# Mamba stage: the drive product on VectorE straight from PSUM, and one scan over two batches

**Profiler page.** One profiled execution on the slowest core, in us unless ns is written; L12 is line 12 of the kernel. 1 busy time (PEld: TensorE's weight loads), 2 busy tenths in 40 slices (PEclk: granted clock), 3 DMA queues, 4 the chain that ended last, 5 costly groups with the idle time before them and its releaser, 6 DMA issues. The chain is left out here.

```text
span 1693.9 us, 19367 instructions
## 1 busy us (share of the span) xinstructions
PE 1028.9 (61%) x6896; PEld 712.1 (42%) x6896; DVE 988.7 (58%) x2121; ACT 487.6 (29%) x1056; POOL 409.5 (24%) x378
## 2 busy tenths in 40 slices
PE   6455478674467875361755557867546788526176
PEld 3222336453245562151642233655434547215074
DVE  3469444475454628788546945447545461777854
ACT  0244112131132113436324411212213121442632
POOL 6024100102230004645202400010224000464420
PEclk9979577686585866555576967768758585755557
DMA  8100000000000000000000000000000000000000
GB/s 147 40 1 1 0 1 1 1 2 1 0 1 1 1 0 1 0 1 0 1 8 2 0 0 1 1 1 2 2 0 1 1 1 0 1 0 1 0 1 5
DMA packets 22615, 9.60 MB, mean 6 GB/s; under 512 B 20261, under 2 KB 21994, under 8 KB 22420
## 3 DMA queue, kind: packets, MB, share of 16 engines
q1 hardware_dynamic: 20980, 8.20, 2.5%
q0 software_dynamic: 1536, 0.12, 0.1%
HBM read 7.98 MB, written 0.34 MB: 5 GB/s over the span
## 5 line engine op out<-in xcount | busy, mean ns | idle before, releaser
L2409 PE MATMUL banks<-ident,attn_frac 82*82 82x82 f32 x256 | 41.5, 343 | 145.3 <-DVE attn_frac L2624 110.0
L609 PE MATMUL banks<-ident,xn 82*64 82x82 f32 x112 | 21.1, 344 | 173.8 <-DVE xn L585 173.8
L597 POOL TENSOR_TENSOR ffn_sums<-ffn_sums,neg_half 82x4 f32<-82x4 f32 (+1 forms) x36 | 50.8, 1426 | 210.0 <-DVE ffn_sums L582 210.0
L2409 PEld LDWEIGHTS banks<-ident,attn_frac 82*82 82x82 f32 x256 | 34.5, 189 | 153.4 <-DVE attn_frac L2624 135.4
L910 DVE TENSOR_TENSOR_SCAN state<-decay,drive 128x164 f32<-128x164 f32 x128 | 93.5, 770 | 1.8 <-POOL drive L703 1.8
L2343 POOL TENSOR_TENSOR attn_mag<-attn_mag,attn_low 82x656 f32<-82x656 f32 x32 | 58.5, 1828 | 145.3 <-DVE attn_low L2580 145.3
L609 PEld LDWEIGHTS banks<-ident,xn 82*64 82x64 f32 x112 | 12.8, 159 | 180.5 <-DVE xn L585 180.5
L703 POOL TENSOR_TENSOR drive<-spread_b,dtx 128x328 f32<-128x328 f32 x64 | 56.5, 886 | 94.6 <-DVE state L910 51.5
L2426 PE MATMUL banks<-attn_vals,attn_aT 82*82 82x64 f32 x512 | 78.2, 346 | 0.0
L2496 ACT ACTIVATE attn_z<-attn_z,attn_peak 82x164 f32<-82x164 f32 x128 | 53.4, 418 | 76.6 <-DVE attn_peak L2598 76.5
L2426 PEld LDWEIGHTS banks<-attn_vals,attn_aT 82*82 82x82 f32 x512 | 74.5, 261 | 1.9
(11 more groups left out here) (540 smaller groups left out, 2925.4 us busy)
## 6 DMA issues: line engine op xcount, KB each, us to landing
n_sel_bc<-c_sel_bc_dram SPq DMA_DIRECT2D x1, 1536.0 KB, 10.5
image<-x_dram SPq DMA_DIRECT2D x18, 48.0 KB, 2.7
n_w<-L_ffn_w_dram SPq DMA_DIRECT2D x2, 320.0 KB
f_Wd<-L_ffn_Wd_dram SPq DMA_DIRECT2D x2, 256.0 KB
f_W<-L_ffn_W_dram SPq DMA_DIRECT2D x2, 256.0 KB
n_sel_expert<-c_sel_expert_dram SPq DMA_DIRECT2D x1, 510.0 KB, 11.9
n_w<-L_ffn_w_dram SPq DMA_DIRECT2D x1, 340.0 KB
out_dram<-h SPq DMA_DIRECT2D x2, 164.0 KB
```

The costliest lines, as they stand in the source:

```text
L597: pool.tensor_tensor(sums, sums, half, ALU.pow).then_inc(rstd_ready, 1)
L2409: last = pe.transpose(ps[4 + par][0:TP, (2 * c + t) * TP:(2 * c + t + 1) * TP], frac[:, i, par, c, t * TP:(t + 1) * TP], w.ident[0:TP, 0:TP])
```

**Timings so far.**

- time, median of 3 runs: 1701.41 us (1700.09 to 1701.67)
- the profiled execution: time, span: 1695.63 us, 1693.9 us
- mean granted TensorE clock: 0.696 of full speed
- busy: PE, VectorE, ScalarE, GpSimd: 1028.9, 988.7, 487.6, 409.5 us
- the scans (L910), 128 of them: 93.5 us, mean 770 ns (466 to 1105 ns)
- GpSimd's drive (L703), 64 of them: 56.5 us, mean 886 ns
- 111 to 175 us of the span: VectorE, PE, GpSimd busy: 59.30, 39.24, 27.67 us of 64, granted clock 0.90

**Task.**

```python
dt = softplus(dt @ dt_proj_w.T + dt_proj_b)
A = -exp(A_log)
dA = exp(dt[..., None] * A)
dBu = dt[..., None] * Bs[:, :, None, :] * xi[..., None]
def step(h, inp):
    a, bu, c = inp
    h = a * h + bu
    y = einsum('bdn,bn->bd', h, c)
    return (h, y)
```

**Modification.** VectorE makes `drive` of step q itself, as PSUM bank times `dtx`, ahead of the scan of step q-1. ScalarE's copy, GpSimd's product, the buffer `spread_b` and the semaphore `b_ready` are gone; TensorE refills a bank of B after `drive_ready`. One scan instruction covers both batches, 328 elements a partition instead of twice 164, and `scanned` counts one for each step.

```diff
--- before.py
+++ after.py
@@ -663,7 +663,6 @@
         bc_rest = sb("bc_rest", [96, GROUPS, COLS])
         bc_mid = sb("bc_mid", [96, GROUPS, COLS], BF16)
         decay = sb("decay", [DI, 4, G, SEQ])
-        spread_b = sb("spread_b", [DI, 3, COLS])
         drive = sb("drive", [DI, 3, G, SEQ])
         state = sb("state", [DI, 3, G, SEQ])
         prod = sb("prod", [DI, 3, COLS])
@@ -681,8 +680,8 @@
             sem, ("b_ps", "c_ps", "decay_ready", "drive_ready", "scanned", "prod_ready", "y_sum"))
         y_ready, mix_ps, mixed, y_turned, yT_ready, fc1_ps, hid_ready, fc2_ps, ffn_ready = map(
             sem, ("y_ready", "mix_ps", "mixed", "y_turned", "yT_ready", "fc1_ps", "hid_ready", "fc2_ps", "ffn_ready"))
-        zero_ready, tanh_ready, xt_ready, dtx_ready, b_ready = map(
-            sem, ("zero_ready", "tanh_ready", "xt_ready", "dtx_ready", "b_ready"))
+        zero_ready, tanh_ready, xt_ready, dtx_ready = map(
+            sem, ("zero_ready", "tanh_ready", "xt_ready", "dtx_ready"))
         block = ctx.enter_context(nc.Block())
         ps = w.psum
 
@@ -695,13 +694,6 @@
                 roots(pool, w, [sums[:, g * U:(g + 1) * U] for g in range(GROUPS)], var_ready, rstd_ready, i * GROUPS)
 
             norm_roots(0)
-            for q in range(Q):
-                pool.wait_ge(dtx_ready, q % GROUPS + 1 if q < GROUPS else GROUPS)
-                pool.wait_ge(b_ready, q + 1)
-                if q >= 3:
-                    pool.wait_ge(scanned, G * (q - 2))
-                pool.tensor_tensor(drive[:, q % 3, :, :].rearrange("p b t -> p (b t)"), spread_b[:, q % 3, :],
-                                   dtx[:, q % GROUPS, :], ALU.mult).then_inc(drive_ready, 1)
             norm_roots(1)
             norm_roots(2)
 
@@ -728,7 +720,7 @@
 
             def product_b(q):
                 if q >= 3:
-                    pe.wait_ge(b_ready, q - 2)
+                    pe.wait_ge(drive_ready, q - 2)
                 pe.matmul(ps[2 + q % 3][:, 0:COLS], w.sel_bc[:, q // GROUPS, :], bc_parts[:, q % GROUPS, :],
                           start=True, stop=True).then_inc(b_ps, 1)
 
@@ -815,13 +807,9 @@
                 if q < GROUPS:
                     act.wait_ge(dt_ready, g + 1)
                 if q >= 4:
-                    act.wait_ge(scanned, G * (q - 3))
+                    act.wait_ge(scanned, q - 3)
                 act.activation(decay[:, q % 4, :, 1:], dt[:, g, :].rearrange("p (b t) -> p b t", b=G)[:, :, 1:],
                                ACT.Exp, scale=w.A[:, n:n + 1]).then_inc(decay_ready, 1)
-                act.wait_ge(b_ps, q + 1)
-                if q >= 3:
-                    act.wait_ge(drive_ready, q - 2)
-                act.activation(spread_b[:, q % 3, :], ps[2 + q % 3][:, 0:COLS], ACT.Copy).then_inc(b_ready, 1)
             for g in range(GROUPS):
                 act.wait_ge(y_turned, g + 1)
                 act.activation(w.xT[0:D, g, :], ps[4 + g][0:D, 0:COLS], ACT.Copy).then_inc(yT_ready, 1)
@@ -899,19 +887,24 @@
             for g in range(GROUPS):
                 dve.wait_ge(dt_ready, g + 1)
                 dve.tensor_tensor(dtx[:, g, :], dt[:, g, :], xi[:, g, :], ALU.mult).then_inc(dtx_ready, 1)
+            dve.wait_ge(dtx_ready, GROUPS)
             for q in range(Q + 2):
+                if q < Q:
+                    dve.wait_ge(b_ps, q + 1)
+                    dve.tensor_tensor(drive[:, q % 3, :, :].rearrange("p b t -> p (b t)"), ps[2 + q % 3][:, 0:COLS],
+                                      dtx[:, q % GROUPS, :], ALU.mult).then_inc(drive_ready, 1)
                 if 1 <= q <= Q:
                     s = q - 1
                     dve.wait_ge(decay_ready, s + 1)
                     dve.wait_ge(drive_ready, s + 1)
                     if s >= 3:
                         dve.wait_ge(prod_ready, s - 2)
-                    for b in range(G):
-                        dve.tensor_tensor_scan(state[:, s % 3, b, :], decay[:, s % 4, b, :], drive[:, s % 3, b, :],
-                                               0.0, ALU.mult, ALU.add).then_inc(scanned, 1)
+                    dve.tensor_tensor_scan(state[:, s % 3, :, :].rearrange("p b t -> p (b t)"), decay[:, s % 4, :, :].rearrange("p b t -> p (b t)"),
+                                           drive[:, s % 3, :, :].rearrange("p b t -> p (b t)"), 0.0, ALU.mult, ALU.add
+                                           ).then_inc(scanned, 1)
                 if q >= 2:
                     s = q - 2
-                    dve.wait_ge(scanned, G * (s + 1))
+                    dve.wait_ge(scanned, s + 1)
                     dve.wait_ge(c_ps, s + 1)
                     if s >= 3:
                         dve.wait_ge(y_sum, s - 2)
```

**Predicted.** VectorE sets the pace of the 32-step mamba loop; a 1.54 us step saves 8.5 us a pass, 17 us for two, less 1 us for TensorE. Predicted 1685 us, range 1678 to 1692; faster by over 0.2% 0.94.

**After the run.** New time over old: 0.9857, so faster.

The changed kernel takes 1676.72 us (median of 4 runs, 1673.11 to 1679.89) against 1701.11 us (4 runs beside it). The ratio is 0.9857, 95% interval 0.9836 to 0.9878. A second, separate timing of the same kernel (6 runs) gave 1677.59 us against 1699.91 us (17 runs), ratio 0.9874, interval 0.9852 to 0.9895.

A forecast was written before the change was run, and what follows sets the result against it.

The forecast's parts named there:

- The sum over the loops: Mamba loops: 0.40 + 0.40 + 0.74 = 1.54 us a step, 49.3 us for 32 against 57.8 us, 17 us for two passes.
- The deduction for TensorE: First steps of a loop: TensorE at its lower clock may hold a step between 1.54 and 1.80 us; 1 us taken off.
- the rest of the program: Stages outside the two loops: no gain counted there, only the loops' 17 us less 1 us for TensorE.
- the work taken from GpSimd: Mamba loop: GpSimd's work, off the path by its dependences, costs VectorE about 0.6 us a step, which the change takes away.
- The strongest rival: Later stages: granted clock falls from 0.696 to 0.68, TensorE takes 24 us more, time near 1709 us; slower given 0.03.

**Why the prediction was right in direction and 8 us short.**

**The main cause.** VectorE's scan reads two tensors from SBUF, and while a GpSimd product runs it stands still, but for its first 0.14 us or so. In the kernel before, GpSimd's product for a later step was released by the end of a scan, so that it began 0.14 us before the next scan and held it until the product ended: the first of the two scans took 1.1 us where the second took 0.47 us, and a step 1.80 us. With the product gone from GpSimd the step is 1.54 us, and each loop takes 49.5 instead of 57.8 us: 16.6 us for the two passes, of the 24.4 us measured (22.3 us in a second timing). The hold is shown from three sides. With the drive product moved to VectorE but the scan still split, the two scans took 0.88 us together and the step 1.59 us. With a useless GpSimd product added to the changed kernel, for which nobody waits, the scan grew from 0.84 to 0.94 us and the kernel took 1685.75 us instead of 1676.7 us. And with the joined scan on the kernel before, and GpSimd's product held back by one scan, the scan took 1.43 us and the gain was gone. GpSimd's product was 0.88 us in the last two.

The Trainium skill, "SBUF — State Buffer", section "SBUF: two separate sides", calls the port pair that VectorE and GpSimd share an exclusive lock: of a VectorE instruction with two SBUF inputs and a GpSimd one that reads SBUF, whichever starts first holds it for the whole instruction, and the other fully blocks. The traces agree on who is held: the scan was, 1.43 against 0.84 us, and the product with a PSUM operand was not, 0.48 us wholly under a GpSimd product. They differ on how long: a held scan ended 0.70 us after the GpSimd product, though it takes 0.84 us alone, so that it did not lose the whole overlap.

**The sum over the loops was right.** The forecast added two products at 0.40 us and one joined scan at an estimated 0.74 us to a new step of 1.54 us, and a loop of 49.3 us. Measured were 1.54 and 49.5 us.

**The deduction for TensorE was not needed.** The forecast took off 1 us, because TensorE at its lower clock might hold the first steps. TensorE did need 1.64 us a step there, yet VectorE kept its 1.54 us: the three banks ahead absorbed a lag of 0.1 us a step until the clock rose. A resource that is a little too slow for a few steps costs nothing behind buffers that are full.

**The step that failed: the rest of the program was held at its old time.** The forecast was 17 us of gain in the loops less the 1 us for TensorE, with 7 us to both sides, and it took up the granted clock only as a way to a slower time. Measured were 24.4 us, 16.6 us of them in the loops: 7.8 us came from elsewhere, 5.7 us in the second timing. This is more than scatter. The loops repeat to 0.02 us between two traces of a kernel, and the intervals of the two timings put the gain at 20.8 and 17.8 us at the least, above what the loops give.

By the traces, two of each kernel, 5.3 us come from outside the loops, in code that the change doesn't touch, and 4.4 us of them after the second loop: 716.7 and 720.6 us before, 714.3 and 714.2 us changed. It begins right behind the loop, in the rest of the mamba stage, with 34.4 and 32.8 us before and 31.3 us twice in the changed kernel, at mean granted clocks of 0.60 and 0.65 against 0.68. From 4 to 5 us behind the loop TensorE was at its lower level, 0.50, for 17.1 and 17.0 us before and for 13.7 and 13.6 us in the changed kernel. Single executions scatter too: one trace of before is 3.9 us longer than the other.

What sets the moments at which the clock changes stays open. A shorter loop is not enough: with the joined scan alone the loops are the shortest of all, 45.4 us, yet the time after the second loop is 718.9 us, and the medians gain 25.0 us where the loops give 24.9 us. With the drive product moved and the scan split the medians gain 11.6 us and the loops 13.5 us. With GpSimd's product held back the medians gain 0.2 us and the loops 3.5 us. So, by the medians, the part outside the loops lies between about 3 us less and 8 us more than nothing, from kernel to kernel, and a range of 7 us around the loops' gain was too narrow.

**What the forecast didn't see: which part of the change earns the gain.** It credited the gain to the work taken from GpSimd and gave the joined scan 0.05 us a step. With that work gone this is right: splitting the scan again costs 0.05 us a step. But on the kernel before, the joined scan alone took the step from 1.80 to 1.37 us, the loops from 57.8 to 45.4 us and the time to 1674.56 us (ratio 0.9851, 0.9835 to 0.9868), as good as the whole change with the drive product still on GpSimd. The parts don't add up: in the loops the joined scan alone gains 24.9 us, the moved product alone 13.5 us, both 16.6 us. In the traces the two engines meet in a different order. With two short scans GpSimd got through a product in 0.88 us, ran ahead, and then waited for a free buffer, that is for the end of a scan, which put its next product right across the following one. With one long scan, GpSimd itself is held, takes 1.41 us a product, never fills its buffers and never waits; its turn falls mostly under VectorE's C product, which has an operand in PSUM and isn't held, so that the scan takes 1.06 us. That this order is what counts is shown: putting the wait one scan later, and nothing else, brought the step back to 1.75 us and the time to 1699.73 us. The changed kernel has no such overlap, since VectorE does all the work of a step itself.

**The strongest rival**, that a lower granted clock elsewhere would eat the gain, went the other way: the mean clock was 0.696 in both first traces, and behind the second loop it was higher in the changed kernel. Its price, 24 us for 0.016 of the mean clock, does not hold either: the kernel before took 1699.79 us in a run at 0.680 and 1699.39 us in one at 0.688.

What stays open: why the clock changes at other moments in the changed kernel. ScalarE's copy of B was never added or taken away by itself either; in the kernel before with the joined scan it was there, at a step of 1.37 us.

**What to carry to other kernels.**

Look for instructions of VectorE that take longer than the same instruction elsewhere in the trace, with a GpSimd instruction over them: no wait shows this stall, only the duration does. Before moving GpSimd's work away, ask what releases it: a product that starts when a scan ends lands on the next scan, while one that runs without a pause can fall under VectorE's work on PSUM. Test the parts of a change one by one; here the small part alone was worth as much as the whole, and in the loops 8.3 us more. And give a forecast for one stage of a long program a range for the unchanged rest, taken from how far that rest moves between traces, here 3 to 4 us in a single stretch.

**What the runs showed of the hardware that I had not expected.**

- The hold is mutual and takes turns. Running back to back with scans, GpSimd's product went from 0.88 to 1.41 us and the scan from 0.84 to 1.06 us, with a step of 1.37 us, while the two undisturbed records add up to 1.72 us. The first part of a scan passes under GpSimd's turn: 180 held scans in three kernels ended 691 to 701 ns after GpSimd's product, though they take 0.84 us alone, so about 0.14 us of them cost nothing. A held scan's length is then its overlap with GpSimd's record plus 0.70 us: 0.24 + 0.70 = 0.94, 0.36 + 0.70 = 1.06 and 0.73 + 0.70 = 1.43 us.
- The loops repeat between executions to within 0.02 us (57.84 and 57.85, 49.54 and 49.54 us), and the scatter of the whole, 1673 to 1682 us in one kernel, shows in the traces as unchanged stretches that take one of a few lengths: of six traces one stretch took 355.2 to 355.6 us at a granted clock of 0.72 in five and 359.3 us at 0.70 in the other.
